# Routed expert tiles of a mixture-of-experts block: 128-row padding, with tiles whose halves may belong to two experts

### What is the reference?

```python
xf = x.reshape(N, C)                              # N = 4 * 1024 tokens, C = 256
shared = new_gelu(xf @ Wfc_s + bfc_s) @ Wproj_s + bproj_s
probs = softmax(xf @ Wr)                          # 8 experts
topk_p, topk_i = top_k(probs, 2)
topk_p = topk_p / sum(topk_p, axis=-1, keepdims=True)
gate = zeros((N, 8)).at[arange(N)[:, None], topk_i].add(topk_p)
for e in range(8):                                # hidden size 1024
    h = new_gelu(xf @ Wfc[e] + bfc[e]) @ Wproj[e] + bproj[e]
    routed = routed + h * gate[:, e:e + 1]
out = x_in + shared + routed
```

### Which lines change?

Each expert's rows are rounded up to 128 instead of 256. The first 31 routed tiles have one expert each as before; 5 mixed tiles follow, unrolled, whose two halves of 128 rows are assigned to experts separately. In a mixed tile the two halves are loaded by two transfers, the up product is made half by half with each half's weights, GELU and the output bias are applied half by half, and the down product, which was made half by half before, takes each half's weights. VectorE works out the expert and the first row of the 10 halves, and a row mapping with three comparison passes in place of two, inside `route_rows`. The last unrolled tiles of TensorE keep the weight offset of a tile in registers from the up to the down product.

```diff
-RT = (N * TOPK + NE * (TS - 1)) // TS
-assert RT % 2 == 1
+UNITS = (N * TOPK + NE * (P - 1)) // P
+FULL = 31
+MIXED = 5
+RT = FULL + MIXED
+HALVES = 2 * MIXED
+FULL_ROWS = FULL * TS
+assert HALVES >= NE and 2 * FULL + HALVES >= UNITS
...
+        def load_mixed(t):
+            sp.wait_ge(fT_ps, t - 1)
+            for h in range(2):
+                n = FULL + 2 * (t - MIXES) + h
+                first = sp.value_load(x_start[0:1, n:n + 1], min_val=0, max_val=NE * ROWS - P)
+                sp.dma_start(X[:, t % 2, h, :], xs_d[bass.ds(first, P), :]).then_inc(Xm_in[t % 2], 16)
...
-        with sp.Fori(FRONT // 2, LASTS // 2 - 2) as i:
+        with sp.Fori(FRONT // 2, MIXES // 2 - 2) as i:
             for s in range(2):
                 load_routed(i + 2, s)
                 store_routed(i, s)
-        for t in range(LASTS - 5, LASTS):
-            if t + 4 < LASTS:
+        for t in range(MIXES - 5, LASTS):
+            if t + 4 < MIXES:
                 load_routed(*half_index(t + 4))
+            elif t + 4 < LASTS:
+                if t + 4 == MIXES:
+                    sp.wait_ge(texp_rdy, 4)
+                load_mixed(t + 4)
             else:
                 load_x(t + 4)
-            store_routed(*half_index(t))
+            if t < MIXES:
+                store_routed(*half_index(t))
+            else:
+                sp.wait_ge(f_yo, t + 1)
+                sp.dma_start(rows_of(ys_d, t - FRONT), yo[:, t % 2]).then_inc(yo_out[t % 2], 16)
...
+        def gelu_mixed(t):
+            n = FULL + 2 * (t - MIXES)
+            e = [act.value_load(texp[0:1, n + h:n + h + 1], min_val=0, max_val=NE - 1) for h in range(2)]
+            for v in range(UJ):
+                act.wait_ge(f_h, UJ * t + v + 1)
+                act.wait_ge(f_lo, UJ * t + v - 3)
+                for j in (2 * v, 2 * v + 1):
+                    for h in range(2):
+                        o = j % 2 * TS + h * P
+                        ins = act.activation(G32[:, j, h * P:(h + 1) * P], ps[:, v, o:o + P], ACT.Gelu_apprx_tanh,
+                                             bias=bfc_t[:, bass.ds(e[h] * FJ + j, 1)], scale=1.0 / WS)
+                ins.then_inc(f_g, 1)
...
+        def count_tiles(ge, where, total, first, to):
+
+            n = first.shape[1]
+            route(dve.tensor_tensor(ge, first.rearrange("p (t a) -> p t a", a=1).broadcast_to([P, n, NE]),
+                                    to.rearrange("p (a e) -> p a e", a=1).broadcast_to([P, n, NE]), ALU.is_ge))
+            route(dve.tensor_reduce(total, ge[:, :, 0:NE - 1], AX.X, ALU.add))
+            dve.tensor_copy(where, total).then_inc(texp_rdy, 1)
+
+        def add_steps(total, ge, product, amounts, first):
+
+            n = total.shape[1]
+            route(dve.tensor_tensor(product[:, :, 0:NE - 1], ge[:, :, 0:NE - 1], amounts[:, 0:NE - 1]
+                                    .rearrange("p (a e) -> p a e", a=1).broadcast_to([P, n, NE - 1]), ALU.mult))
+            route(dve.tensor_reduce(total, product[:, :, 0:NE - 1], AX.X, ALU.add))
+            route(dve.tensor_tensor(total, total, first, ALU.add))
+
+        def steps_of(change, values):
+
+            route(dve.tensor_tensor(change[:, 0:NE - 1], values[:, 1:NE], values[:, 0:NE - 1], ALU.subtract))
 
         def route_rows():
+            hge, hgs = (row_s[:, 128 * n:128 * n + HALVES * NE].rearrange("p (t e) -> p t e", e=NE) for n in range(2))
+            hcount, hstart = row_s[:, 256:256 + HALVES], row_s[:, 288:288 + HALVES]
+            hfirst = starts[:, FULL:]
+            route(dve.tensor_scalar(smalli[:, 16:16 + NE], smalli[:, 0:NE], 7, 7, ALU.logical_shift_right,
+                                    ALU.logical_shift_left))
+            route(dve.tensor_copy(units_e, smalli[:, 16:16 + NE]))
+            route(dve.tensor_scalar(full_to, full_to, float(FULL_ROWS), None, ALU.min))
+            route(dve.tensor_copy(cover_e[:, 0:1], full_to[:, 0:1]))
+            route(dve.tensor_tensor(cover_e[:, 1:NE], full_to[:, 1:NE], full_to[:, 0:NE - 1], ALU.subtract))
+            route(dve.tensor_tensor(rest_e, units_e, cover_e, ALU.subtract))
+            route(dve.tensor_tensor_scan(rest_to, rest_e, rest_e, 0.0, ALU.add, ALU.bypass))
+            route(dve.tensor_tensor(rest_from, rest_to, rest_e, ALU.subtract))
+            count_tiles(hge, texp[:, FULL:], hcount, hfirst, rest_to)
+            route(dve.tensor_tensor(behind_full, base_slot[:], cover_e, ALU.add))
+            route(dve.tensor_tensor(skip_e, behind_full, rest_from, ALU.subtract))
+            steps_of(change_e, skip_e)
+            add_steps(hstart, hge, hgs, change_e, hfirst)
+            route(dve.tensor_scalar(hstart, hstart, skip_e[:, 0:1], None, ALU.add))
+            route(dve.scalar_tensor_tensor(last_e, next_slot[:], -float(P), base_slot[:], ALU.add, ALU.max))
+            steps_of(change_e, last_e)
+            add_steps(hcount, hge, hgs, change_e, last_e[:, 0:1].broadcast_to([P, HALVES]))
+            dve.tensor_tensor(x_start[:, FULL:], hcount, hstart, ALU.min).then_inc(texp_rdy, 1)
+
+            route(dve.tensor_scalar(no_rest, rest_e, 0.0, None, ALU.is_equal))
+            route(dve.tensor_scalar(size_e, no_rest, float(P), float(P), ALU.mult, ALU.add))
+            route(dve.tensor_tensor(last_e, next_slot[:], size_e, ALU.subtract))
+            route(dve.tensor_tensor(last_e, last_e, base_slot[:], ALU.max))
+            route(dve.tensor_tensor(shift_e, units_e, size_e, ALU.subtract))
+            route(dve.tensor_tensor(shift_e, shift_e, last_e, ALU.subtract))
+            route(dve.tensor_tensor(shift_e, shift_e, base_slot[:], ALU.add))
+            route(dve.tensor_scalar(no_rest, no_rest, -float(NE * ROWS), None, ALU.mult))
+            route(dve.tensor_tensor(no_rest, no_rest, behind_full, ALU.add))
+            route(dve.tensor_tensor(last_e, last_e, no_rest, ALU.max))
+            route(dve.scalar_tensor_tensor(to_half, rest_from, float(FULL_ROWS), full_to, ALU.add, ALU.subtract))
+            route(dve.tensor_tensor(to_next, cover_e, to_half, ALU.subtract))
+            route(dve.scalar_tensor_tensor(to_next, to_next, -float(ROWS), shift_e, ALU.add, ALU.subtract))
             route(dve.tensor_copy(row_f, posi[:].rearrange("p t k -> p (t k)")))
-            shift, moved = small[:, 11, 0:NE], small[:, 12, 0:NE]
-            route(dve.tensor_tensor(shift, small[:, 6, 0:NE], small[:, 9, 0:NE], ALU.subtract))
-            route(dve.scalar_tensor_tensor(shift, shift, -float(TS), base_slot[:], ALU.add, ALU.add))
-            route(dve.tensor_tensor(moved, small[:, 8, 0:NE], shift, ALU.add))
-
-            def behind(bounds, amounts, n):
+
+            def behind(total, bounds, amounts, n, before):
 
                 ge = row_ge[:, :, 0:n]
                 spread_e = lambda a: a.rearrange("p (a e) -> p a e", a=1).broadcast_to([P, 2 * TT, n])
@@ -1306,11 +1390,11 @@
                                         spread_e(bounds), ALU.is_ge))
                 route(dve.tensor_tensor(ge, ge, spread_e(amounts), ALU.mult))
                 route(dve.tensor_reduce(row_skip, ge, AX.X, ALU.add))
-
-            behind(base_slot[:, 1:NE], moved[:, 0:NE - 1], NE - 1)
-            route(dve.tensor_tensor(row_new, row_f, row_skip, ALU.subtract))
-            behind(small[:, 9, 0:NE], shift, NE)
-            route(dve.tensor_tensor(row_f, row_new, row_skip, ALU.add))
+                route(dve.tensor_tensor(total, before, row_skip, ALU.add))
+
+            behind(row_new, base_slot[:, 1:NE], to_next[:, 0:NE - 1], NE - 1, row_f)
+            behind(row_new, behind_full, to_half, NE, row_new)
+            behind(row_f, last_e, shift_e, NE, row_new)
...
+            if what == "mixed":
+                n = FULL + 2 * (t - MIXES)
+                e = [dve.value_load(texp[0:1, n + h:n + h + 1], min_val=0, max_val=NE - 1) for h in range(2)]
+                for h in range(2):
+                    ins = dve.scalar_tensor_tensor(yo[:, s, h], y[:, h], 1.0 / WS, bpj[:, bass.ds(e[h] * D, D)],
+                                                   ALU.mult, ALU.add)
+                ins.then_inc(f_yo, 1)
+                return
...
+        def weights_at(t):
+
+            if not MIXES <= t < LASTS:
+                return weights_of(*half_index(t), t < LASTS)
+            n = FULL + 2 * (t - MIXES)
+            return [pe.value_load(texp[0:1, n + h:n + h + 1], min_val=0, max_val=NE - 1) * EW + EW for h in range(2)]
...
-                    n = 0
-                    for c in range(KC):
-                        o = c * 1024 + (2 * v + a) * P
-                        for wpart, xpart in ((0, 0), (0, 1), (1, 0)):
-                            ins = pe.matmul(ps[:, v, a * TS:(a + 1) * TS],
-                                            wts[:, bass.ds(w0 + (wpart * PART + o), P)], XT[:, s, 2 * xpart + c, :],
-                                            start=n == 0, stop=n == 5)
-                            n += 1
```

(100 more changed lines are left out.)

### What did one profiled run look like?

The page is one execution under the profiler, slowest core; times in us unless marked ns, Lnnn a source line. Parts: engine busy times, 40 slices in busy tenths (PEclk is TensorE's granted clock), DMA queues, the critical chain, the costliest instruction groups (busy, mean ns, idle before and its releaser), DMA issues.

```text
span 1172.0 us, 28893 instructions
## 1 busy us (share of the span) xinstructions
PE 1088.5 (93%) x10194; PEld 774.7 (66%) x10195; DVE 732.2 (62%) x1513; ACT 604.8 (52%) x1034; POOL 223.7 (19%) x281
## 2 busy tenths in 40 slices
PE   6269999999997889999999999999999999999995
PEld 4135444544452334434899899899899899899894
DVE  5446686878786888754767544554554554554675
ACT  0136788677876888888555233233233223224441
POOL 1112121305212351430310000000000000001775
PEclk9579999999998999999999999999999999999998
DMA  8011131432334354455977111111111111112675
GB/s 293 18 37 55 37 104 60 145 130 92 122 118 154 109 179 146 153 171 185 342 234 271 47 54 45 45 54 45 49 50 45 54 45 45 54 46 91 192 217 158
DMA packets 77664, 131.46 MB, mean 112 GB/s; under 512 B 8464, under 2 KB 45584, under 8 KB 77456
## 3 DMA queue, kind: packets, MB, share of 16 engines
q1 hardware_dynamic: 71440, 113.58, 29.4%
q0 software_dynamic: 6144, 16.79, 4.5%
HBM read 78.17 MB, written 52.17 MB: 111 GB/s over the span
## 4 chain that ended last, share of the span: by engine, by line
PE 78%; POOL 7%; issue 5%; ACT 4%; DVE 4%; DMA 1%; POOLq 0%; DVEq 0%; SPq 0%; ACTq 0%
PE ps L1620 21%; PE ps L1639 21%; PE ps L1569 10%; PE ps L1555 7%; POOL wts L872 5%; PE ps L1474 5%; PE ps L1551 3%; ACT wts L944 3%; PE ps L1491 2%; PE ps L1486 2%; PE ps L1598 2%; PE ps L1497 1%; PE ps L1578 1%; PE ps L1512 1%; DMA xs_d<-wts,posi 1%
## 5 line engine op out<-in xcount | busy, mean ns | idle before, releaser
L963 ACT ACTIVATE work<-ps,bfc_t 128x256 f32<-128x256 f32 x408 | 171.1, 470 | 351.5 <-PE ps L1620 351.4
L944 ACT ACTIVATE wts<-ps 128x1024 f32<-128x1024 f32 (+3 forms) x384 | 292.2, 815 | 55.4 <-PE ps L1555 53.8
L1620 PE MATMUL ps<-work,wts 128*128 128x256 f16 x2640 | 297.5, 273 | 0.0
L1620 PEld LDWEIGHTS ps<-work,wts 128*128 (+1 forms) x2640 | 258.0, 98 | 29.8
L1639 PE MATMUL ps<-wts,work 128*128 (+1 forms) x2448 | 275.4, 273 | 0.0
L1639 PEld LDWEIGHTS ps<-wts,work 128*128 128x128 f16 x2448 | 237.5, 98 | 26.6
L1569 PE MATMUL ps<-wts 128*32 128x512 f32 (+3 forms) x1536 | 165.1, 502 | 0.0
L872 POOL DMA_INDIRECT wts<-ys_d,work x64 | 64.8, 1013 | 480.4 <-DMA ys_d<-stage 461.2
L1345 DVE TENSOR_TENSOR work<-work 128x512 f16<-128x512 f32 x204 | 138.9, 692 | 13.1 <-ACT work L974 7.7
L1327 DVE COPY work<-ps 128x1024 f16<-128x1024 f16 x55 | 38.0, 690 | 164.9 <-PE ps L1598 164.0
L1555 PE MATMUL ps<-wts 64*128 64x512 f16 (+3 forms) x768 | 122.6, 335 | 7.0 <-ACT wts L944 6.6
(11 more groups left out here) (163 smaller groups left out, 1019.3 us busy)
## 6 DMA issues: line engine op xcount, KB each, us to landing
wl_d<-split SPq DMA_DIRECT2D x32, 512.0 KB, 4.9
wts<-wl_d SPq DMA_DIRECT2D x32, 512.0 KB
work<-xs_d SPq DMA_DIRECT2D x39, 256.0 KB, 2.6
ys_d<-stage SPq DMA_DIRECT2D x39, 256.0 KB, 2.0
wts<-x SPq DMA_DIRECT2D x16, 512.0 KB, 4.3
stage<-L_ffn_Wfc SPq DMA_DIRECT2D x16, 512.0 KB, 4.5
stage<-L_ffn_Wproj SPq DMA_DIRECT2D x16, 512.0 KB, 4.9
fs_d<-wts SPq DMA_DIRECT2D x8, 512.0 KB, 3.0
```

The source lines that it names most:

```text
L944: act.activation(pbuf[:, u % 4, :, 0:w], ps[:, 2 * (u % 2):2 * (u % 2) + 2, 0:w], ACT.Exp, scale=HD ** -0.5).then_inc(e_done, 1)
L963: ins = act.activation(G[:, j, :], ps[:, v, a * TS:(a + 1) * TS], ACT.Gelu_apprx_tanh, bias=bfc_t[:, bass.ds(e * FJ + j, 1)], scale=1.0 / WS)
L1620: ins = pe.matmul(ps[:, v, a * TS:(a + 1) * TS], wts[:, bass.ds(w0 + (wpart * PART + o), P)], XT[:, s, 2 * xpart + c, :], start=n == 0, st ...
```

### How long did it take before?

| | |
|---|---|
| median of 3 runs | 1173.08 us (1172.4 to 1173.58) |
| profiled execution, its time / its span | 1173.97 us / 1172.0 us |
| PE (TensorE) busy | 1088.5 us, 93% of the span |
| DVE (VectorE) busy | 732.2 us, 62% |
| ACT (ScalarE) busy | 604.8 us, 52% |
| POOL (GpSimd) busy | 223.7 us, 19% |
| routed and shared up matmuls, L1620 | 2640, 297.5 us busy |
| down matmuls, L1639 (some records missing) | 2448, 275.4 us busy |
| granted TensorE clock, mean | 0.974 of full speed |

### What did the forecast say?

TensorE was taken to bound the routed stage: 1173.1 - 32.8 (three tiles) + 8.7 (stall) + 0.7 (mixed up products) + 1 (bias steps and clock) = 1150.7 us, range 1146 to 1158 us.

### Faster or slower?

| | before | after |
|---|---|---|
| median of 12 runs | 1173.74 us (1172.4 to 1175.01) | 1169.94 us (1165.46 to 1171.92) |
| profiled execution, its time / its span | 1173.97 / 1172.0 us | 1169.86 / 1167.9 us |
| PE busy | 1088.5 us | 1074.2 us |
| up matmuls | 2640 | 2736 |

A forecast was written before the change was run, and what follows sets the result against it.

The forecast's parts named there:

- The tiles taken away: Routed stage, bound by TensorE: three tiles fewer at 10.93 us each take away 32.8 us.
- the pace of a mixed tile's up product: Mixed tiles: 96 matmuls of 128 columns at the transposes' 0.056 us, about 5.4 us; 0.7 us more over five.
- The prediction's own way to the other side: Mixed tiles: 128-column matmuls run at 0.109 us, 26 us over five; with a longer stall about 1178 us; slower 0.03.
- The stall in front of the first routed tile: Before the first routed up product: VectorE's row mapping about 9.5 us longer, XT late, TensorE stands 8.7 us, once.
- the clock: After the stall: TensorE's clock and the last tile's two bias steps may together cost 1 us.
- The tail: After the last routed store: GpSimd's gathers end the kernel, and a shorter routed stage moves them forward whole.
- GELU in halves: Mixed tiles, ScalarE: GELU comes in halves and ScalarE has room; no cost was given.

### Why was the prediction wrong?

- **The range.** 1150.7 us, between 1146 and 1158, was forecast, and 1169.94 us was measured. The direction was right, the size was not: 3.8 us were gained in place of 22.

- **The tiles taken away: right.** Three tiles of 10.93 us are 32.8 us. With constant weight addresses in the mixed up products and the row mapping moved behind the last full tile, which takes both costs below away, the kernel took 1143.79 us against 1173.75 us before, 30 us less. (The constant addresses are those of two fixed experts, so this run is a measure and not a kernel to use.)

- **The step that failed: the pace of a mixed tile's up product.** The prediction took it from the transposes, 128 columns with a weight load each at 0.056 us, and gave a mixed tile 0.15 us more than a full one, 0.7 us over five. The five up products took 7.98 to 8.72 us, 41.86 us in all, where five full ones take 26.2: 15.7 us more. This is the main cause. A transpose's weights lie at a constant address; an expert's do not, and two of three weight loads of the up product have a register operation in front that works the address out. The operation lasts 46 ns, but one follows the other at 0.124 us in the median and at 0.131 us in the mean of the mixed up products. A full tile has 32, about 4.2 us at that pace, hidden in 5.24 us of matmuls; a mixed tile has 64, about 8.4 us, beside matmuls that need 5.36 us. With constant addresses in those products alone (of two fixed experts) each took 5.36 us, 0.0558 us per matmul, and the kernel 1154.72 us, 15.2 us less. With 96 register operations per tile in place of 64 and the same number of matmuls, the up products took 12.21 to 12.60 us, 0.129 us per operation, and the kernel 1189.6 us in its one run.

  The prediction's own way to the other side named the weight load and the address register, and priced a mixed tile's matmul at 0.109 us, 26 us over five tiles. The matmuls ran at 0.083 to 0.091 us. The mechanism was there, seen and set aside; the register operations stand in the trace of the kernel before, and were not counted against the time of a matmul half as long. The weight load was no part of it: it is there with constant addresses too.

  The Trainium skill, on the page "TensorE: Matmul & The Clock Gate", section "Back-to-back issue gap", gives about 81 ns per matmul for a stream of weight loads and matmuls of 128 columns. The changed kernel's 0.083 us seems to agree, but the same stream with constant addresses ran at 0.0558 us, so here the address made the pace, and the measurement decides.

- **The stall in front of the first routed tile: right in its cause, too short.** Some 34 small steps and a third comparison pass were to hold VectorE 9.5 us longer and leave TensorE idle for 8.7 us. VectorE's row mapping took 15.2 us in place of 5.7, and TensorE stood idle for 8.85 us. The term that was mis-sized is the clock: 1 us had been set aside for it and the last tile's two bias steps together, and the clock alone took 3.09 us. The clock fell to 0.50, the lower level of 1.2 GHz, during the idle time and stayed there for most of the up product behind it, which took 8.33 us in place of 5.24. With most of the row mapping moved behind the last full tile, that product took 5.24 us again, nothing waited in front of it, and the kernel took 1157.44 us, 12.5 us less. The Trainium skill, on the page "TensorE: Matmul & The Clock Gate", section "Part 1: The HAM clock gate", says that an idle TensorE falls to half its clock; the trace agrees with its 0.50.

- **The tail: 1.4 us.** From the end of the last routed down product to the end of the span, 95.87 us became 97.31 us. The store of the last routed result was issued 2.18 us after that product in place of 1.50, behind two expert numbers read by VectorE's queue and two bias steps; and the first gather began 2.98 us after that, in place of 2.30. Of those 0.68 us, 0.11 is the store's own transfer, 2.16 us in place of 2.05; why GpSimd began later behind it, no run shows.

- **GELU in halves: right.** 80 half activations took 0.368 us each in the mean, and no wait for them stands in the chain of waits of the mixed tiles.

### What carries over to other kernels?

Before a matmul whose weight address comes from a register is made shorter, count the register operations in front of its weight loads, multiply by the distance at which they follow one another (0.13 us here, not the 46 ns that one lasts), and compare with the time of the matmuls: the longer of the two is the estimate. A pace read from matmuls at constant addresses is a lower bound only. When small serial work is added to an engine off the critical path, find the one place where the critical engine next waits for it, compare with the slack there, and move the work that is needed late to a stretch with room. An idle time of TensorE is charged twice when the clock falls: here 8.85 us and then 3.09 us.

### What was not expected of the hardware?

A register operation in front of a weight load lasts 46 ns in the trace, but the weight loads' queue passed one only every 0.124 us in the median. So its price depends on what stands beside it: nothing in a full tile with 32 beside 5.24 us of matmuls, 47 ns each with 64 in a mixed tile, 127 ns for each one added beyond that.

The changed kernel's runs lie within 6.5 us of each other, and those with constant addresses, where the stall stayed, within 3.9 us; those of the kernel before lie within 2.6 us, those with the row mapping moved within 0.9 us, and those with both within 1.6 us. The changed kernel's fastest run, 1165.46 us, had a mean granted clock of 0.972, the other eleven 0.968 or 0.969. That the stall and its clock are what varies fits this, but no run isolates it.
